# Logit bias ahead of the norm's spreads, and the last stage's norm taken chunk by chunk

**Profile.** One profiled execution on the slowest core, in us unless ns is written; L12 is line 12 of the kernel. 1 busy time (PEld: TensorE's weight loads), 2 busy tenths in 40 slices (PEclk: granted clock), 3 DMA queues, 4 the chain that ended last, 5 costly groups with the idle time before them and its releaser, 6 DMA issues. The chain is left out here.

```text
span 639.7 us, 10411 instructions
## 1 busy us (share of the span) xinstructions
PE 582.8 (91%) x3117; PEld 436.4 (68%) x3117; DVE 484.2 (76%) x854; ACT 408.7 (64%) x800; POOL 342.3 (54%) x323
## 2 busy tenths in 40 slices
PE   6899998899999994599898878999999998999996
PEld 5577777477776773477665556778678676877684
DVE  4999995368889882686657454989988628889886
ACT  3888652356776781584798725677677725777673
POOL 5100033306897992100099634289889660899795
PEclk9999999989999997697999989799999998999999
DMA  3400004004985622901267000089986000687571
GB/s 46 84 2 1 2 2 84 0 2 125 234 211 161 189 59 34 164 1 34 35 191 208 5 1 0 24 226 237 226 210 173 0 1 9 191 193 188 163 184 36
DMA packets 57579, 62.96 MB, mean 98 GB/s; under 512 B 16696, under 2 KB 32640, under 8 KB 57536
## 3 DMA queue, kind: packets, MB, share of 16 engines
q1 hardware_dynamic: 56656, 61.62, 38.9%
q10 hardware_dynamic: 880, 0.79, 0.7%
HBM read 60.30 MB, written 1.05 MB: 96 GB/s over the span
## 5 line engine op out<-in xcount | busy, mean ns | idle before, releaser
L774 POOL TENSOR_TENSOR hid_lo<-area,hid_hi 128x512 fp32r<-128x512 f32 x216 | 274.6, 1296 | 111.1 <-ACT hid_hi L742 106.8
L734 ACT ACTIVATE ps<-ps 128x512 f32<-128x512 f32 x168 | 98.5, 586 | 64.1 <-DVE area L913 36.2
L742 ACT ACTIVATE hid_hi<-area 128x512 fp32r<-128x512 f32 x216 | 134.7, 624 | 0.4 <-DVE area L892 0.2
L913 DVE TENSOR_TENSOR area<-ps,area 128x512 f32<-128x512 f32 x192 | 123.8, 682 | 11.1 <-POOL hid_lo L774 4.3
L564 PE MATMUL ps<-x,w_hi 128*128 128x512 f32 x384 | 126.8, 408 | 2.4 <-ACT ps L734 1.9
L901 DVE TENSOR_TENSOR area<-ps,area 128x512 f32<-128x512 f32 x168 | 108.3, 686 | 26.8 <-PE ps L567 23.8
L567 PE MATMUL ps<-x,w_lo 128*128 128x512 f32 x384 | 122.9, 402 | 0.0
L608 PE MATMUL ps<-hid_hi,dn 128*128 128x512 f32 x216 | 90.3, 418 | 4.4 <-POOL hid_lo L774 4.4
L564 PEld LDWEIGHTS ps<-x,w_hi 128*128 128x128 f32 x384 | 73.2, 192 | 25.9 <-ACT ps L734 5.2
L567 PEld LDWEIGHTS ps<-x,w_lo 128*128 128x128 f32 x384 | 73.9, 192 | 17.2
L608 PE MATMUL ps<-hid_lo,dn 128*128 128x512 f32 x216 | 85.4, 396 | 0.0
(11 more groups left out here) (330 smaller groups left out, 908.3 us busy)
## 6 DMA issues: line engine op xcount, KB each, us to landing
area<-shares SPq DMA_DIRECT2D x96, 512.0 KB, 5.1
raw_up<-in_L_ffn_w SPq DMA_DIRECT2D x16, 256.0 KB, 5.3
area<-in_L_ffn_w SPq DMA_DIRECT2D x10, 256.0 KB, 6.8
raw_dn<-in_L_ffn_w SPq DMA_DIRECT2D x4, 256.0 KB, 5.9
shares<-area SPq DMA_DIRECT2D x4, 128.0 KB, 2.3
raw_up<-in_L_ffn_W SPq DMA_DIRECT2D x2, 256.0 KB, 7.9
out<-X SPq DMA_DIRECT2D x2, 256.0 KB, 3.1
area<-in_L_conv_ew SPq DMA_DIRECT2D x1, 288.0 KB, 3.5
```

What stands on the lines that cost most here:

```text
L734: nc.scalar.activation(act_s[:, c % 2, :] if early else ps[:, 4 + c % 2, :], ps[:, c % 2, :], ACT.Silu)\
L742: nc.scalar.activation(hid_hi[:, c % NB, :], hid[:, c % NB, :], ACT.Copy).then_inc(S("hid_hi"), 1)
L774: nc.gpsimd.tensor_tensor(hid_lo[:, c % NB, :], hid[:, c % NB, :], hid_hi[:, c % NB, :].bitcast(F32), ALU.subtract).then_inc(S("hid_lo"), 1)
L913: nc.vector.tensor_tensor(hid[:, c % NB, :], ps[:, 4 + c % 2, :], ring[:, c // 2 % RING, c % 2, :] if gelu else gated[:, c % NB, :], ALU.m ...
```

**Starting point.**

- median of 3: 647.26 us (645.18 to 648.75)
- the profiled execution's own time: 641.46 us
- its span in the trace: 639.7 us
- granted TensorE clock, mean: 0.964
- PE busy: 582.8 us (91%)
- DVE busy: 484.2 us (76%)
- ACT busy: 408.7 us (64%)
- POOL busy: 342.3 us (54%)

**Computes.**

```python
def _L3_conv_ref(x, gamma, beta, running_mean, running_var, W):
    inv = jax.lax.rsqrt(running_var + BN_EPS)
    xn = (x - running_mean[None, :, None, None]) * (gamma * inv)[None, :, None, None] + beta[None, :, None, None]
    xb = bin_active(xn)                       # +1 or -1
    xp = jnp.pad(xb, ((0, 0), (0, 0), (PAD, PAD), (PAD, PAD)), constant_values=-1.0)
    out = jax.lax.conv_general_dilated(xp, W, window_strides=(STRIDE, STRIDE), padding='VALID', dimension_numbers=('NCHW', 'OIHW', 'NCHW'))
    return out

def _L3_ffn_ref(x, gate_w, gate_b, w1, w2, w3):
    logits = jnp.einsum('bsd,de->bse', x, gate_w) + gate_b
    probs = jax.nn.softmax(logits, axis=-1)
    top_probs, top_idx = jax.lax.top_k(probs, 2)
    ...
    h1 = jnp.einsum('bsd,edh->bseh', x, w1)
    h2 = jnp.einsum('bsd,edh->bseh', x, w2)
    hidden = jax.nn.silu(h1) * h2
    expert_out = jnp.einsum('bseh,eho->bseo', hidden, w3)
    return jnp.einsum('bseo,bse->bso', expert_out, dispatch)

def _layernorm(x, axis=-1, eps=1e-05):
    m = jnp.mean(x, axis=axis, keepdims=True)
    v = jnp.var(x, axis=axis, keepdims=True)
    return (x - m) / jnp.sqrt(v + eps)
```

**Patch.** The bias matmul of the logits is issued between a norm's statistics and its spreads in all four stages. In the last stage TensorE issues the first chunk's centring and variance among the second chunk's taps, then the first spread, the second chunk's centring and variance, bias, the first chunk's logits, the second spread and the second chunk's logits. ScalarE and VectorE take that norm's steps chunk by chunk; the first chunk's reciprocal comes right behind its residual sum.

```diff
@@ -317,9 +317,36 @@
 
 
         def ln_tensor(pe, k):
+            if k == 7:
+                ln_spread(pe, k, 0)
+                ln_center(pe, k, 1)
+                ln_variance(pe, k, 1)
+                gate_bias(pe, 3)
+                gate_logits(pe, 3, 0)
+                ln_spread(pe, k, 1)
+                return
             ln_stats(pe, k)
+            gate_bias(pe, k // 2)
             for ch in range(NCH):
                 ln_spread(pe, k, ch)
+
+        def gate_bias(pe, l):
+
+            E = EXPERTS[l]
+            pe.wait_ge(S("ffn_consts"), FFN_CONSTS)
+            nc.tensor.matmul(ps[:, 5, 0:NT * E], ones_row[0:1, :], gbias[0:1, l, 0:E].unsqueeze(1).broadcast_to([1, NT, E]),
+                             start=True, stop=False)
+
+        def gate_logits(pe, l, ch):
+
+            E = EXPERTS[l]
+            pe.wait_ge(S("w_split"), PBASE[l] + 1)
+            pe.wait_ge(S("ln_done"), 2 * (2 * l + 1) + ch + 1)
+            for b in range(4 * ch, 4 * ch + 4):
+
+                mm = nc.tensor.matmul(ps[:, 5, b * 2 * E:(b + 1) * 2 * E], xn[:, b * P:(b + 1) * P], gate[:, :, 0:E],
+                                      start=False, stop=(b == BLOCKS - 1))
+            return mm
 
         def ln_stats(pe, k):
             for ch in range(NCH):
@@ -379,7 +406,7 @@
                                      ACT.Sqrt, bias=ln_eps[k % 2][:]).then_inc(S("ln_sd"), 1)
 
             square(0)
-            if k and k % 2 == 0:
+            if k == 7 or k and k % 2 == 0:
                 copy(0)
                 root(0)
                 square(1)
@@ -404,8 +431,9 @@
                 dve.wait_ge(S("ln_spread"), 2 * k + ch + 1)
                 nc.vector.tensor_tensor(xn[:, cols], ps[:, 2 + ch, :], xc[:, cols], ALU.mult).then_inc(S("ln_done"), 1)
 
-            inverse(0)
-            if k and k % 2 == 0:
+            if k != 7:
+                inverse(0)
+            if k == 7 or k and k % 2 == 0:
                 scaled(0)
                 if k == 4:
                     dve.wait_ge(S("ln_done"), 2 * 4 + 1)
@@ -621,15 +649,9 @@
             pe.wait_ge(S("sel_done"), 1)
             pe.wait_ge(S("w_split"), PBASE[l] + 1)
 
-            pe.wait_ge(S("ffn_consts"), FFN_CONSTS)
-            nc.tensor.matmul(ps[:, 5, 0:NT * E], ones_row[0:1, :], gbias[0:1, l, 0:E].unsqueeze(1).broadcast_to([1, NT, E]),
-                             start=True, stop=False)
-            for ch in range(NCH):
-                pe.wait_ge(S("ln_done"), 2 * (2 * l + 1) + ch + 1)
-                for b in range(4 * ch, 4 * ch + 4):
-
-                    mm = nc.tensor.matmul(ps[:, 5, b * 2 * E:(b + 1) * 2 * E], xn[:, b * P:(b + 1) * P], gate[:, :, 0:E],
-                                          start=False, stop=(b == BLOCKS - 1))
+            if l < 3:
+                gate_logits(pe, l, 0)
+            mm = gate_logits(pe, l, 1)
             mm.then_inc(S("logits"), 1)
 
             if l == 1:
@@ -1953,6 +1975,8 @@
                 pe.wait_ge(S("xb_done"), ch + 1)
                 for t in range(9):
                     for w in (WB_hi, WB_lo):
+                        if ch and w is WB_hi and t in (3, 6):
+                            (ln_center if t == 3 else ln_variance)(pe, 7, 0)
                         mm = nc.tensor.matmul(ps[:, ch, :], w[:, t, :],
                                               xb[:, 2 * ch:2 * ch + 2, t // 3:t // 3 + IMG, t % 3:t % 3 + IMG],
                                               start=(t == 0 and w is WB_hi), stop=(t == 8 and w is WB_lo))
@@ -1983,6 +2007,10 @@
                 cols = slice(ch * CH, (ch + 1) * CH)
                 dve.wait_ge(S("binary"), ch + 1)
                 nc.vector.tensor_tensor(X[:, cols], X[:, cols], ps[:, ch, :], ALU.add).then_inc(S("x_updated"), 1)
+                if ch == 0:
+
+                    dve.wait_ge(S("ln_sd"), 2 * 7 + 1)
+                    nc.vector.reciprocal(rstd[:, 0:4, :], sd[:, 0:4, :]).then_inc(S("ln_rstd"), 1)
 
 
         FFN_CONSTS = 16 * (4 + 1 + P // EMAX)
```

**Effect.** Run time went up by 1.0%.

The changed kernel took 653.64 us (median; 650.71 to 658.03) against 646.03 us (642.38 to 648.75) for the kernel before, measured alongside. The ratio is 1.0103, with a 95% interval of 1.0072 to 1.0134: slower by about 1%, and 0.1 us above the upper end of the forecast range, 653.5. Ratios and intervals come from a separate estimate over the single runs, without the one run each of two experiments' kernels that fell in a slower state of the chip, and are not quotients of the medians (653.64 over 646.03 would be 1.0118).

The account below looks back on a forecast made before the run. The prediction took TensorE to bound the kernel where the change acts. It added 2.2 us for the last stage and 0.3 us for the other three to 647.3, giving 649.8 us, range 645.5 to 653.5.

Parts of the forecast that it names:

- The bias moves at 0.1 us a stage: Stages 0 to 2: bias ahead of spreads keeps the logits' end but delays products and low halves, about 0.1 us each.
- a slack of 0.3: Stages 0 to 2: products and low halves of x2, coming later, have only 0.3 us before they delay the gating.
- The first chunk's centring and variance, moved among the taps, are worth nothing: Last stage: gapless taps end about 1.9 us later, and the same 1.9 us leave the stretch behind.
- The last stage's new waits, with the second chunk left to run alone, cost 2.2 us: Last stage: square 0.7, product 0.8, low halves ending last 0.4; gating starts 1.9, with hand-overs 2.2 us later.
- The rival, that the move among the taps pays and a later clock drop shrinks, at 645.5 us: Last stage: centring and variance slip cheaply between taps, 1.9 us and more return; faster by over 0.5% given 0.08.

**Why the prediction had the direction right and the size wrong.**

The kernel became slower by 1.03% (0.72 to 1.34%), 7.6 us between the medians; the forecast was 2.5 us, with most of its chance (0.57) on a time within 0.5% of before and 0.35 on what came. The main cause of what was measured is a fall of TensorE's clock onto work that nothing hides: of the 7.6 us by which the norms of stages 0 to 2 and the last stage together grew in the profile, some 4.3 us are matmuls at half clock, and the rest is the new order (an estimate: 2.9 us in the norms, whose growth of 3.7 us is 0.8 us of order by the norms that kept their clock, and 1.4 us in the last stage, worked out below). With the bias alone moved ahead of the spreads in stages 0, 1 and 2 the kernel was 0.72% slower (0.35 to 1.10%); with the last stage alone reordered it was 0.41% slower (0.07 to 0.76%). The two shares make up the whole within their intervals. In the profile of the change they are 3.7 and 3.8 us, and the forecast gave the first of them 0.3 us.

**The bias moves at 0.1 us a stage: the step that failed.** The forecast moved a block of 0.6 us and took every matmul behind it at the length it had before. At full clock the move did cost only 0.2 to 0.3 us (from centring to gating, stage 2 of the change 8.68 against 8.45 us, stage 1 with the bias alone moved 8.30 against 7.96), which the forecast's own figures give, 0.6 us less a slack of 0.3; it wrote 0.1. But the 32 spread matmuls, 1.97 us before, took 3.23 and 3.35 us in stages 0 and 1, at a granted clock of 0.58 and 0.56. Before the fall in stage 0 TensorE had done 16 two-column variance matmuls and then the bias, which fills one partition row, in 2.6 us with no gap. In the order of before the spreads stood between those two groups. There the clock fell in stages 0 and 2 only behind bias and logits, around the start of the gating, in work that the gating on VectorE covers (stage 0: granted clock 0.52 over 3.43 us), and in stage 1 not at all (1.00 from 301 to 331 us of the span, with the gating at 311). So in stage 0 the change brought a fall forward onto the chain, and in stage 1 it added one. In all, TensorE was busy for 594.0 us instead of 582.8 with the same 3117 matmuls.

Three more kernels bear on this being cause and not luck. A second, useless copy of the bias put ahead of the spreads, with the real one left behind them, made the kernel 0.77% slower (0.32 to 1.22%) and in its profile spreads ran at half clock in two norms of three. Three dense matmuls in the same place, a longer delay (0.86 against 0.62 us), left all three norms at full clock and cost 0.10% (-0.25 to 0.45%). The bias ahead of the centring, so that dense work parts it from the variance, left all three at full clock too and gave 0.24% less time (0.55% less to 0.07% more). Over all eight profiles, one of each kernel, the spreads of stages 0 to 2 ran at half clock in 6 of 9 norms with the bias right behind the variance, and in none of 15 without it; the second spread of the reordered last stage did in all three profiles that have it, the spreads of the old order in none of five. The mean clock over all runs of each kernel goes the same way: medians of 0.948 for the change, 0.954 with the bias alone moved and 0.950 with the second copy, against 0.960 before and 0.962 with the dense matmuls and with the bias ahead of the centring. Which of the norms is hit changes from one profile to another, and that was not explained. Nor was it shown what in the bias matmul counts, its single partition row or something else, as no run changed one of them alone or touched the variance.

The Trainium skill, page "TensorE: Matmul & The Clock Gate", section "What's actually happening", says that the gate follows how busy TensorE has recently been. The runs agree that what TensorE did just before decides (bias or dense matmuls in the same place), but the trace of the change does not agree that time spent busy measures it: TensorE was busy for 2.59 of the 2.59 us before the fall in stage 0.

**The first chunk's centring and variance, moved among the taps, are worth nothing: as forecast, though no run has this move alone.** The taps are gapless, so the moved steps lengthened them by 1.78 us (first to last tap's start 10.84 against 9.06 us; forecast 1.9), and the stretch from there to the gating did not get shorter (10.57 against 8.52 us), since what the steps freed went into the waits and the clock of the next paragraph.

**The last stage's new waits, with the second chunk left to run alone, cost 2.2 us: right in mechanism, and the sum misses a term.** The waits measured 0.69 us for the square and 0.95 us for the product (forecast 0.7 and 0.8), and the low halves of x2 end at 542.17, later than logits at full clock would (540.88 and 1.08 us). The whole stretch is 3.83 us longer. About 1.4 us of that is the clock: the product starts 2.00 us behind the second spread's start against 1.21 us for the first, 0.79 us more, and the gating starts at 542.80 rather than at 542.17, 0.63 us. The rest, 2.4 us, is the forecast's 2.2. Filling the waits did not keep the clock up: with dense matmuls in them, and the idle time ahead of the variance cut from 0.69 to 0.22 us, the second spread still took 1.91 us. Before that fall TensorE had done the variance, the bias and the first logits, 2.62 us without a gap. The Trainium skill, same page, section "HAM oscillation — how this bites in real kernels", tells of falls that come from waits for data; here filling most of the wait did not keep the clock up ahead of that spread.

**The rival, that the move among the taps pays and a later clock drop shrinks, at 645.5 us.** It named the right quantity, the clock, and had its sign wrong: the half-clock stretches grew and moved to where they cost.

**What to carry to other kernels.**

When a matmul is moved, look at what TensorE does right before it and what follows, not only at the wait it fills: here a one-row matmul put right behind sixteen two-column ones brought half-clock stretches onto the critical chain, and the same matmul with dense work between the two did not. In the profile, read the same group's duration before and after; 1.97 us that becomes 3.2 us at an unchanged count, with a granted clock of 0.58 beside it, is a clock, not a wait. And steps moved into a stretch where the engine has no gap lengthened it by what they take, 1.78 us, while the chunk left to run alone exposed its hand-overs, waits of 0.69 and 0.95 us.

**What the runs showed of the hardware.**

- The clock fell to half behind work on which TensorE was busy without a gap: in stage 0 of the changed kernel 1.97 us, nearly all two-column matmuls, and 0.62 us of bias, granted clock 1.00, then 0.58 over the next 3.17 us.
- With three 512-column matmuls (0.86 us) in the place of that bias the clock stayed at full in the spreads and logits of all three norms.
- At half clock small matmuls roughly double as well: 16 logits matmuls took 3.62 us against 1.97, and the bias 1.22 against 0.69, so it is the clock that sets their length here.
